# One PSUM bank and one exponential for several heads in narrow score columns

### Which function is being tuned?

```python
scores = jnp.einsum('bqhd,bkhd->bhqk', q, k)
scores = scores + jnp.einsum('bqr,bkr->bqk', q_rope, k_rope)[:, None]
scores = scores / math.sqrt(HD + D_R)
scores = jnp.where(causal[None, None], -jnp.inf, scores)
w = jax.nn.softmax(scores, axis=-1)
attn = jnp.einsum('bhqk,bkhd->bqhd', w, v).reshape(Bb, Tt, D_MODEL)
return attn @ W_o
...
x = x + attention(xn) + mixture_of_experts(xn)
```

### What was edited?

`units(n)` gives the score units of column n: with 512 or 384 queries four units of one head, with 256 two units of two heads, with 128 one unit of four heads. The heads of a unit have their matmuls one after the other into neighbouring parts of one bank, with one signal after the last; ScalarE then takes one exponential over the unit. The products of probabilities and values and the ring jobs that stood between those matmuls come behind them, and the waits count units (`exps`). Banks rotate by unit.

```diff
+def units(n):
+    width = BANK - columns(0)[n % NCOL][2]
+    heads = max(1, min(G4, BANK // width))
+    return [(j, heads, width) for j in range(0, G4, heads)]
+
+def exps(n):
+    return sum(len(units(m)) for m in range(n))
...
-    for u in range(NG * NCOL * G4):
-        banks.append(wide[u % 5] if u // G4 > last else 4 + u % 3)
+    for n in range(NG * NCOL):
+        for _ in units(n):
+            u = len(banks)
+            banks.append(wide[u % 5] if n > last else 4 + u % 3)
...
                 if diagonal:
-                    pool.wait_ge(exp_done, G4 * (n + 1))
+                    pool.wait_ge(exp_done, exps(n + 1))
...
-                    for j in range(G4):
+                    ring = parts(slots[n])
+                    for j0, heads, width in units(n):
                         act.wait_ge(s_ready, u + 1)
-                        if n >= 3 and j == 0:
+                        if n >= 3 and j0 == 0:
                             act.wait_ge(pv_done, n - 2)
-                        act.activation(probs[:, n % 3, j, at:BANK], bank(sbank[u], at), ACT.Exp, scale=float(EXP_SCALE)
-                                       ).then_inc(exp_done, 1)
+                        act.activation(probs[:, n % 3, j0:j0 + heads, at:BANK],
+                                       bank(sbank[u], 0, heads * width).rearrange("p (j n) -> p j n", j=heads),
+                                       ACT.Exp, scale=float(EXP_SCALE)).then_inc(exp_done, 1)
                         u += 1
-                        ring = parts(slots[n])
-                        if j:
-                            ring_results(ring[j - 1])
-                        if j == G4 - 1:
-                            ring_results(ring[j])
...
+                        for j in range(j0, j0 + heads):
+                            if j:
+                                ring_results(ring[j - 1])
+                            if j == G4 - 1:
+                                ring_results(ring[j])
...
-                    for j in range(G4):
-                        slot = G4 * (g % GPB) + j
+                    for j0, heads, width in units(n):
                         before_u = [v for v in range(u) if sbank[v] == sbank[u]]
                         if before_u:
                             pe.wait_ge(exp_done, before_u[-1] + 1)
...
-                        pe.matmul(bank(sbank[u], at), stack(slot, (0, ALL_ROWS), 1, kt * PART, (kt + 1) * PART),
-                                  stack(slot, (0, ALL_ROWS), 0, c * BANK + at, (c + 1) * BANK),
-                                  start=True, stop=True).then_inc(s_ready, 1)
+                        for j in range(j0, j0 + heads):
+                            slot = G4 * (g % GPB) + j
+                            mm = pe.matmul(bank(sbank[u], (j - j0) * width, (j - j0 + 1) * width),
+                                           stack(slot, (0, ALL_ROWS), 1, kt * PART, (kt + 1) * PART),
+                                           stack(slot, (0, ALL_ROWS), 0, c * BANK + at, (c + 1) * BANK),
+                                           start=True, stop=True)
+                        mm.then_inc(s_ready, 1)
                         u += 1
-                        if j % 2 == 0 and n >= 2 and n not in (MID, MID + 1):
-                            prob_values(n - 2, j // 2)
-                        run_ring(ring[j])
+                        for j in range(j0, j0 + heads):
+                            if j % 2 == 0 and n >= 2 and n not in (MID, MID + 1):
+                                prob_values(n - 2, j // 2)
+                            run_ring(ring[j])
```

More of the change, by code:

```diff
@@ L510, in _ @@
                                 sp.wait_ge(qk_store[1], 16)
-                                sp.wait_ge(s_ready, G4 * NCOL * (g - GPB + 1))
+                                sp.wait_ge(s_ready, exps(NCOL * (g - GPB + 1)))
                             load_group(g)
@@ L712, in _ @@
                         act.activation(rw[:, 1, :], rw[:, 0, :], ACT.Exp).then_inc(gexp_done, 1)
-                    for j in range(G4):
+                    ring = parts(slots[n])
+                    for j0, heads, width in units(n):
                         act.wait_ge(s_ready, u + 1)
-                        if n >= 3 and j == 0:
+                        if n >= 3 and j0 == 0:
                             act.wait_ge(pv_done, n - 2)
-                        act.activation(probs[:, n % 3, j, at:BANK], bank(sbank[u], at), ACT.Exp, scale=float(EXP_SCALE)
-                                       ).then_inc(exp_done, 1)
+                        act.activation(probs[:, n % 3, j0:j0 + heads, at:BANK],
+                                       bank(sbank[u], 0, heads * width).rearrange("p (j n) -> p j n", j=heads),
+                                       ACT.Exp, scale=float(EXP_SCALE)).then_inc(exp_done, 1)
                         u += 1
-                        ring = parts(slots[n])
-                        if j:
-                            ring_results(ring[j - 1])
-                        if j == G4 - 1:
-                            ring_results(ring[j])
[L725 to L728, removed]
+                        for j in range(j0, j0 + heads):
[3 more added lines that the diff above has]
+                                ring_results(ring[j])
+                            if j == OUT_AFTER and k == TPC + 1:
+                                output_rows(CPB * g)
+                            if j == OUT_AFTER and k == 1 and g:
+                                output_rows(CPB * g - 1)
             output_rows(CPB * NG - 1)
@@ L839, in experts @@
                     pe.wait_ge(*taken(last_before(mid_ring, act)))
-                pe.wait_ge(exp_done, G4 * MID)
+                pe.wait_ge(exp_done, exps(MID))
                 pe.wait_ge(ld_w3, 16)
@@ L958, in prob_values @@
                     return
-                pe.wait_ge(exp_done, G4 * (n + 1))
+                pe.wait_ge(exp_done, exps(n + 1))
                 if diagonal:
```

### Where does the old version spend its time?

The page is one execution under the profiler, slowest core; times in us unless marked ns, Lnnn a source line. Parts: engine busy times, 40 slices in busy tenths (PEclk is TensorE's granted clock), DMA queues, the critical chain, the costliest instruction groups (busy, mean ns, idle before and its releaser), DMA issues.

```text
span 446.6 us, 9051 instructions
## 1 busy us (share of the span) xinstructions
PE 383.9 (86%) x3272; PEld 200.5 (45%) x3273; DVE 285.3 (64%) x597; ACT 251.3 (56%) x506; POOL 120.5 (27%) x149
## 2 busy tenths in 40 slices
PE   0998767868898989993998999989999999998885
PEld 0478323323333433441447888854534334333233
DVE  4786678888778777662663455564589979881001
ACT  1356094336556657772786344364576776767950
POOL 1100353001786860210010000017026626512020
PEclk9999559889989999997999999998999999999996
DMA  8959244610282184158110111129203811101000
GB/s 288 367 202 175 55 88 92 149 35 1 57 187 58 37 185 104 47 122 130 49 47 2 47 47 47 62 81 186 41 7 75 160 19 33 38 0 50 2 25 23
DMA packets 35996, 38.22 MB, mean 86 GB/s; under 512 B 3408, under 2 KB 27608, under 8 KB 35320
## 3 DMA queue, kind: packets, MB, share of 16 engines
q1 hardware_dynamic: 33608, 32.84, 30.6%
q0 software_dynamic: 2048, 4.20, 3.8%
q10 hardware_dynamic: 304, 0.70, 0.5%
HBM read 13.48 MB, written 11.67 MB: 56 GB/s over the span
## 4 chain that ended last, share of the span: by engine, by line
PE 62%; DVE 14%; DMA 9%; issue 5%; SPq 5%; ACT 2%; POOL 2%; POOLq 0%; DVEq 0%; ACTq 0%
PE ps L965 14%; PE ps L1015 11%; PE ps L875 5%; DVE maxima L1307 5%; PE ps L825 5%; DVE maxima L1312 4%; PE ps L885 4%; SPq L434 3%; PE ps L815 3%; PE ps L876 3%; PE ps L816 2%; PE ps L817 2%; DMA xin<-xbuf 2%; DMA xbuf<-x_rows,rows_i 2%; PE ps L942 2%
## 5 line engine op out<-in xcount | busy, mean ns | idle before, releaser
L717 ACT ACTIVATE probs<-ps 128x512 f32<-128x512 f32 (+3 forms) x384 | 176.1, 492 | 107.4 <-PE ps L1015 102.9
L1307 DVE TENSOR_REDUCE maxima<-ps 128x1 f32<-128x1024 f32 (+3 forms) x128 | 128.8, 1022 | 47.3 <-PE ps L878 45.6
L599 POOL TENSOR_SCALAR_AFFINE_SELECT probs<-probs 128x512 f32<-128x512 f32 x64 | 40.7, 637 | 244.1 <-ACT probs L717 241.9
L965 PE MATMUL ps<-probs,v_aug 128*9 128x256 f32 (+2 forms) x1280 | 94.0, 367 | 5.0 <-POOL probs L599 2.6
L1015 PE MATMUL ps<-stack_b 122*128 122x512 f16 (+3 forms) x288 | 85.2, 333 | 0.4 <-ACT probs L717 0.3
L1312 DVE TENSOR_REDUCE maxima<-ps 128x2 f32<-128x256 f32 (+1 forms) x64 | 51.2, 823 | 17.7 <-PE ps L887 17.5
L875 PE MATMUL ps<-stack_b 120*128 120x512 f16 x96 | 37.5, 391 | 10.0 <-DVE maxima L1307 9.6
L661 ACT ACTIVATE silu<-ps,b_e,scales 128x256 f32<-128x256 f32 x48 | 24.4, 559 | 30.1 <-PE ps L817 30.1
L1015 PEld LDWEIGHTS ps<-stack_b 122*128 122x128 f16 x288 | 25.3, 99 | 35.8 <-ACT probs L717 17.8
L1259 DVE SCALAR_TENSOR_TENSOR hid<-ps,b_t,silu 128x256 f32<-128x256 f32 x48 | 21.0, 480 | 29.2 <-PE ps L825 24.4
L965 PEld LDWEIGHTS ps<-probs,v_aug 128*9 128x9 f32 x1280 | 19.4, 88 | 42.7 <-issue 22.5
(11 more groups left out here) (163 smaller groups left out, 465.5 us busy)
## 6 DMA issues: line engine op xcount, KB each, us to landing
stack_b<-rope_s SPq DMA_DIRECT2D x12, 512.0 KB
xbuf<-zeros SPq DMA_DIRECT2D x1, 3072.0 KB, 20.2
stack_b<-rope_s SPq DMA_DIRECT2D x12, 256.0 KB
xin<-xbuf SPq DMA_DIRECT2D x24, 128.0 KB, 2.3
ybuf<-xs SPq DMA_DIRECT2D x6, 512.0 KB, 3.2
raw<-w SPq DMA_DIRECT2D x2, 1024.0 KB, 8.6
qkbuf<-planes SPq DMA_DIRECT2D x2, 1024.0 KB, 5.4
stack_a<-rope_s SPq DMA_DIRECT2D x6, 256.0 KB, 6.7
```

The costliest lines, as they stand in the source:

```text
L599: pool.affine_select(out=p, in_=p, compare_op=ALU.is_ge, fill=0.0, base=0, pattern=[[0, G4], [1, PART]], channel_multiplier=-1).then_inc(m ...
L717: act.activation(probs[:, n % 3, j, at:BANK], bank(sbank[u], at), ACT.Exp, scale=float(EXP_SCALE)).then_inc(exp_done, 1)
L965: mm = pe.matmul(bank(7, a, z, p0=32 * j, p1=32 * j + HD + 1), v_aug[:, tile, G4 * (g % GPB) + j, :], probs[:, n % 3, j, a:z], start=(kt = ...
L1307: ins = dve.tensor_reduce(maxima[:, g % 2, j, i:i + 1], ps[:, b0 * BANK:b0 * BANK + (i + 1) * PART], AX.X, ALU.max)
```

### What were the times without the change?

| what | value |
|---|---|
| time, median of 3 runs | 448.76 us (448.74 to 449.0) |
| span of the profiled execution | 446.6 us |
| PE busy (TensorE matmul) | 383.9 us, 86% |
| DVE busy (VectorE) | 285.3 us, 64% |
| ACT busy (ScalarE) | 251.3 us, 56% |
| POOL busy (GpSimd) | 120.5 us, 27% |
| mean granted TensorE clock | 0.946 |

### What was expected?

The prediction saw TensorE, VectorE and ScalarE handing work round in a ring, with GpSimd setting the pace between 120 and 170 us. It counted 0.65 us in 12 of 16 narrow pairs, 7.8 us, giving 441 us, range 434 to 447.3.

### Did it help?

Faster: a run takes 1.0% less time than it did.

| what | before | after |
|---|---|---|
| time, median of 4 runs each | 448.88 us | 444.50 us (442.76 to 446.0) |
| ratio to the kernel before | 1 | 0.9898, 95% interval 0.9854 to 0.9943 |
| span of the profiled execution | 446.6 us | 442.6 us |
| mean granted TensorE clock of that execution | 0.946 | 0.949 |

The kernel is 1.0% faster, 4.4 us by the medians. First the page of the kernel after: the lines of the exponential (now line 732), the maxima (1327), the mask (613), the products of probabilities and values (981) and the score matmul (1032), in the same columns as those shown of before.

A forecast was written before the change was run, and what follows sets the result against it.

The forecast's parts named there:

- 7.8 us: Whole kernel: the forecast gain, counted as 0.65 us for each of 12 of the 16 pairs of narrow columns.
- the sum: Whole kernel: 0.65 us per narrow pair, 12 of 16 pairs counted, 7.8 us in all, giving 441 us.
- 0.65 us for a pair of narrow columns, in 12 of 16 pairs: Narrow column pairs: each gains 0.65 us, not the 0.84 us of exponentials plus waits; 12 pairs make 7.8 us.
- the idle time of ScalarE before the narrow exponentials: ScalarE: 18.6 + 20.4 us of waiting for score matmuls that themselves waited for a bank; part of it goes.
- VectorE's 4.3 us per group: VectorE: its idle time per group, 4.3 us, can shrink, as its work lies mostly in the wide columns.
- TensorE's busy share of 97%: Stretches from 328 to 393 us: TensorE's 97% busy time includes the latency of matmuls that start after a wait.
- A pair of narrow columns lasts 5.35 us: Narrow pair from 343.48 to 348.83 us: lasts 5.35 us, with 0.60 + 0.50 us of ScalarE waiting for TensorE.
- the wait of 0.50 us: Narrow pair: one of two listed ScalarE waits for TensorE, 0.60 + 0.50 us, counted within its 5.35 us.
- ScalarE saves 13.4 us: Narrow exponentials, eight groups: 80 of 384 go, saving 5.3 us and 8.1 us, together 13.4 us of ScalarE's time.
- GpSimd's scatters swallow the gain in 4 of 16 pairs: Between 120 and 170 us: scatters and masks, busy 35.1 of 50 us, set the pace; only 12 pairs count.
- The burst of score matmuls starves VectorE: Narrow pairs: products and maxima jobs held back, VectorE starves 0.2 us in each of 16, mask wait grows; about 452 us.
- The stated way to the other side: Whole kernel: strongest way to a slower result, score matmul bursts delaying products and maxima jobs; about 452 us, slower 0.10.

### Why was the prediction right in its direction and range, and wrong in where the time comes from?

The prediction was 441 us in a range of 434 to 447.3 us, faster. The kernel took 444.5 us. The direction held and the range held; the gain was 4.4 us in place of 7.8 us, and most of the steps to it did not hold.

- **The main cause, as measured.** All of the gain that can be measured comes from the last six narrow columns (a column is a block of 128 keys against up to 512 queries for four heads, narrow with 256 or 128), from column 82 on. With heads sharing a bank there alone the kernel took 445.89 us, 0.75% less than the kernel before (interval 0.5 to 1.0%); with sharing everywhere but there it took 449.31 us, ratio 1.001 (0.9973 to 1.0047). That gain has two parts. At full clock the stretch from column 82 to the last exponential is 33.25 in place of 34.78 us, 1.5 us, of which the column ahead of it pays 0.1 us back. The other part, about 1.7 us, is read as TensorE's clock: in two of four traces with the old end (a bank and an exponential for each head from column 82 on) it fell to half there, in none of four with the new end; and when TensorE's three largest waits there were filled with matmuls whose results nothing reads, the kernel before took 447.16 in place of 449.10 us, though its end at full clock was only 0.26 us shorter. The two parts together are about 3.1 us. The changed kernel gained 4.4 us in the first comparison and 3.2 us when both kernels were run again (445.73 against 448.90 us).

- **The range was met in part by luck.** A large part of the measured gain is clock, which the sum did not hold, and the pairs of narrow columns gave far less than they were counted for.

- **0.65 us for a pair of narrow columns, in 12 of 16 pairs: wrong, and the step that failed.** Ahead of those last columns, a whole group of 12 columns with two pairs went from 32.69 to 32.60 us, 0.05 us for a pair. I had read the idle time of ScalarE before the narrow exponentials, and VectorE's 4.3 us per group, as time that would shrink; VectorE's idle time is 4.6 us in the changed kernel. The exponential is not what the next step waits for: with one exponential per head again, and all else of the change kept, the group took 32.65 us. TensorE works through one stream in order, and it has the same score matmuls, products (of probabilities and values) and maxima jobs (scores that VectorE reduces to row maxima) in it as before. With the four score matmuls in a row the column of 128 queries is 0.39 us shorter; the products and the maxima job that stood between those matmuls now stand behind them, ahead of the score matmuls that follow, and the columns around the two pairs of a group are longer by 0.11, 0.06, 0.30 and 0.21 us. ScalarE, done earlier, waits 0.98 us for the first score matmul of the next column, whose exponential followed the last narrow one without a wait before. TensorE's busy share of 97%, which the prediction had explained away as latency, comes closer to what the runs show. That TensorE's stream sets the pace is read from the traces; no run took work out of it.

- **A pair of narrow columns lasts 5.35 us: misread.** The rows of the profile join exponentials of different shapes, and 348.83 us is the second exponential of the wide column behind the pair. The pair lasts from 343.48 to 347.73 us, 4.25 us, and the wait of 0.50 us that was counted to it belongs to that wide column and stands in the changed kernel too.

- **ScalarE saves 13.4 us: mis-sized, and off the path.** The exponentials of the columns of 512, 256 and 128 queries together fell by 10.3 us of busy time (109.2 + 22.7 + 16.1 to 137.7 us), since the old narrow ones partly overlapped: 64 of 383 ns would be 24.5 us and were 22.7 us. The Trainium skill, "ScalarE: Activation LUTs", section "What ACT_TABLE_LOAD costs", says that back-to-back ACTIVATEs overlap by about 93 ns; the trace agrees, with three of 383 ns in 0.98 us, some 0.08 us for each overlap. Little of the 10.3 us mattered: with the matmuls regrouped, but one exponential per head as before, the kernel took 445.74 us, and its end was 33.43 us against 33.25 us. So 1.35 of the 1.53 us there come from the score matmuls in a row and their shared banks, which no run tells apart. TensorE's busy time from the start of column 82 to the last product fell from 31.3 to 30.3 us for the same matmuls, with the exponentials shared or not.

- **The end was not set apart from the rest.** The prediction took all pairs alike but for those beside GpSimd's scatters. In the groups the maxima jobs that TensorE makes for VectorE stand in the same stream; in the end, from its second column on, none are left, and there a shorter column stays shorter: 1.48 to 1.09, 2.30 to 2.13, 1.26 to 1.09 and, for the last one, 1.32 to 0.60 us. That the missing maxima jobs are the reason is argued from this, not shown by a run.

- **GpSimd's scatters swallow the gain in 4 of 16 pairs: not needed.** Ahead of the end, the pairs far from the scatters gain only 0.05 us each.

- **The burst of score matmuls starves VectorE: in part right.** The stated way to the other side was that the products and maxima jobs behind the burst come late and 0.2 us is lost per pair. The columns around the bursts did lose 0.68 us in a group, and VectorE idles 0.3 us longer in it; but this stayed below the 0.79 us that the two columns of 128 queries won.

- **Half clock was not in the sum at all.** The profile of before showed a mean granted clock of 0.946 and no half clock in the end, since that one execution had none there. In two other executions with the old end it did fall there, and the same columns took 36.25 and 39.13 us in place of 34.78 us. The Trainium skill, "TensorE: Matmul & The Clock Gate", section "What's actually happening", says that how many matmuls run at the low clock varies from run to run of the same kernel; the runs here agree, with mean granted clocks from 0.937 to 0.950 for one and the same kernel and times from 446.1 to 452.2 us.

What stays open: why TensorE kept its clock in all four traces with the new end, which may be chance. Its busy share from column 82 on is no higher (29.12 of 33.25 against 30.64 of 34.78 us) and its three large waits are as long (1.43, 1.29 and 1.17 us against 1.51, 1.02 and 1.17 us). Nor does every fall follow a wait: one in the old end came 9.3 us behind the last of those waits, and the profile shows TensorE busy in all of these 9.3 us. Four traces of each are few; the mean clock of the runs (0.943 to 0.945 in the sets with the old end, 0.948 to 0.951 in those with the new one) and the filled waits carry the reading, and not a count of falls. The two traces of the kernel before itself had no half clock in the end and took as long as its other executions; their 48.1 and 52.7 us at half clock lay ahead of that stretch and behind it. That the whole of the clock's share in the changed kernel comes from the end, and none from the start, was argued from one early start (64.0 us) in a kernel that was no faster, not shown by a run of its own.

### What carries over to other kernels?

A wait of one engine for another is not time to be had when the engine waited for runs one ordered stream: ask what in that stream gets shorter, and follow the freed time to the next job in it. Look for the stretch where an engine has lost its other work, most often the end, since a saving stays a saving there. And when a change is worth a per cent, compare several traces of each kernel piece by piece at equal granted clock, because the clock of one execution can move more than the change does.

### What was not expected of the hardware?

The same kernel took from 446.1 to 452.2 us on one chip, after three runs within 0.26 us of each other had suggested a spread of nothing; the granted clock of those runs went from 0.950 to 0.937. Work that nobody reads can pay: 14 matmuls of 512 columns in TensorE's waits, 1.47 us for the first six, took 1.9 us off the time. The granted clock fell to 0.50 at 424.60 us of one trace though the profile shows TensorE busy in all of the 9.3 us before. Columns at full clock repeat between executions to about 0.02 us, so that a change of 0.06 us in a 2.4 us column could be read from single traces.
